# Gathering the token rows of eight experts ahead of the expert loop, with split token tiles stationary and the selections moving

## What was changed

The rows of all eight experts are gathered ahead of the loop into a new SBUF tile `xs_all` (128 x 8 x 640). For each of eight feature chunks, a chunk of the token tile is stationary and the selections of four experts (320 columns) move. The token tiles are now split into a high and a low part in fp32r (`fN_s`, laid over the third weight buffer of `w_s`), and `sel` is fp32r; each chunk is 8 matmuls, into two PSUM banks of four. ScalarE evicts one group of four experts and VectorE the other. Half tile 1 of the first pass stands behind the gather instead of ahead of it. In the loop TensorE has no gather; ScalarE and VectorE split the next expert's rows out of `xs_all` at half tile 32. The adapter reads `xs_all`. The final sum is written into `x_sb` instead of a tile of its own, and the late buffers are laid out anew in less space.

```diff
 COMBINE = 9
-COMB_BANKS = (4, 3, 7, 2)
+COMB_BANKS = (4, 7, 3, 2)
+GROUP = E // 2 * SLOTS
+XS_AT = 32
 TURN = 3
...
         raw = sb("raw", [P, RAW, HT])
-        sel = sb("sel", [P, NT, E * SLOTS])
+        sel = sb("sel", [P, NT, E * SLOTS], F32R)
+        xs_all = sb("xs_all", [P, NC, E * SLOTS])
         xs_s = [sb(f"xs_{n}", [P, NC, SLOTS], F32R) for n in ("hi", "lo")]
         hid_s = [sb(f"hid_{n}", [P, 2, 4, SLOTS], F32R) for n in ("hi", "lo")]
         shid_s = [sb(f"shid_{n}", [P, 4, TOK], F32R) for n in ("hi", "lo")]
         y_s = [sb(f"y_{n}", [SLOTS, 2, HALF], F32R) for n in ("hi", "lo")]
         ct_e = sb("ct_e", [SLOTS, TOK], F32R)
-        late = sb("late", [P, 9488])
+        late = sb("late", [P, 6736])
         late_part = part_of(late)
         fN = late_part(0, [NT, D])
-        a_sb = late_part(6992, [HALF], rows=SLOTS)
+        shid = late_part(0, [4, TOK])
+        hid = late_part(1024, [4, SLOTS])
+        a_sb = late_part(1344, [HALF], rows=SLOTS)
         fT = late_part(2048, [NC, TOK])
         combT = late_part(2048, [E, TOK], rows=SLOTS)
-        shid = late_part(4096, [4, TOK])
-        xs = late_part(7824, [NC, SLOTS])
-        hid = late_part(7504, [4, SLOTS])
-        wd_sb = late_part(5376, [NC, AR])
-        wub_sb = late_part(5632, [2, HALF], rows=AR + 1)
-        ga = late_part(6656, [SLOTS], rows=AR + 1)
-        gs = late_part(6736, [TOK], rows=AR + 1)
-        swub_sb = late_part(8464, [2, HALF], rows=AR + 1)
+        wd_sb = late_part(4096, [NC, AR])
+        wub_sb = late_part(4352, [2, HALF], rows=AR + 1)
+        swub_sb = late_part(5376, [2, HALF], rows=AR + 1)
+        ga = late_part(6400, [SLOTS], rows=AR + 1)
+        gs = late_part(6480, [TOK], rows=AR + 1)
+        fN_s = [w[:, 2, :].rearrange("p (t d) -> p t d", t=NT) for w in w_s]
         ps = stack.enter_context(nc.psum_tensor("ps", [P, 8, HALF], F32))
...
         wd_in, wub_in, swub_in = sem("wd_in"), sem("wub_in"), sem("swub_in")
+        fN_hi_done, fN_lo_done = sem("fN_hi_done"), sem("fN_lo_done")
         gather_ps, xs_hi_done, xs_ready = sem("gather_ps"), sem("xs_hi_done"), sem("xs_ready")
+        all_act, all_dve = sem("all_act"), sem("all_dve")
         adapt_ps, ga_ready, gs_ready = sem("adapt_ps"), sem("ga_ready"), sem("gs_ready")
...
                     sp.wait_ge(out_ready, 2 * t + a + 1)
-                    sp.dma_start(out_v[:, t, a * HALF:(a + 1) * HALF], out_sb[:, t, a * HALF:(a + 1) * HALF])\
+                    sp.dma_start(out_v[:, t, a * HALF:(a + 1) * HALF], x_sb[:, t, a * HALF:(a + 1) * HALF])\
                         .then_inc(out_stored, 16)
...
-            def gathered_hi(count):
-
-                act.wait_ge(gather_ps, count)
-                nc.scalar.activation(xs_s[0][:, :, :].rearrange("p (a c) s -> p a (c s)", a=2), ps[:, 0:2, 0:4 * SLOTS],
-                                     ACT.Copy).then_inc(xs_hi_done, 1)
-                nc.scalar.activation(xs.rearrange("p (a c) s -> p a (c s)", a=2), ps[:, 0:2, 0:4 * SLOTS], ACT.Copy)\
-                    .then_inc(xs_hi_done, 1)
+            def expert_rows_hi(e):
+
+                at = slice(e * SLOTS, (e + 1) * SLOTS) if isinstance(e, int) else bass.ds(e * SLOTS, SLOTS)
+                nc.scalar.activation(xs_s[0][:, :, :], xs_all[:, :, at], ACT.Copy).then_inc(xs_hi_done, 1)
...
                     nc.scalar.activation(ga[0:AR, :], ps[0:AR, 7, 0:SLOTS], ACT.Gelu).then_inc(ga_ready, 1)
+                if n == XS_AT and not (isinstance(e, int) and e == E - 1):
+                    expert_rows_hi(e + 1)
                 if n == 5:
...
             layernorm_drain(2, 1.0, fT)
+            act.wait_ge(ln_h_ready[2], NT)
+            nc.scalar.activation(fN_s[0], fN, ACT.Copy).then_inc(fN_hi_done, 1)
             act.wait_ge(lnT_act[2], NT)
...
             nc.scalar.activation(gs[0:AR, :], ps[0:AR, 7, 0:TOK], ACT.Gelu).then_inc(gs_ready, 1)
+            for c in range(NC):
+                act.wait_ge(gather_ps, c + 1)
+                nc.scalar.activation(xs_all[:, c, 0:GROUP], ps[:, 2 * (c % 2), 0:GROUP], ACT.Copy).then_inc(all_act, 1)
+            act.wait_ge(all_act, NC)
+            expert_rows_hi(0)
             half(0, 2)
-            gathered_hi(1)
             act.wait_ge(norm_lo, NT)
...
                 rows_hi(e + 2)
-                gathered_hi(e + 2)
             for n in range(AHEAD, NHALF):
...
-            def gathered_lo(count):
-                dve.wait_ge(xs_hi_done, 2 * count)
-                nc.vector.tensor_tensor(xs_s[1][:, :, :].rearrange("p (a c) s -> p a (c s)", a=2), ps[:, 0:2, 0:4 * SLOTS],
-                                        xs_s[0][:, :, :].bitcast(F32).rearrange("p (a c) s -> p a (c s)", a=2), ALU.subtract)\
+            def expert_rows_lo(e):
+                dve.wait_ge(xs_hi_done, e + 1)
+                at = slice(e * SLOTS, (e + 1) * SLOTS) if isinstance(e, int) else bass.ds(e * SLOTS, SLOTS)
+                nc.vector.tensor_tensor(xs_s[1][:, :, :], xs_all[:, :, at], xs_s[0][:, :, :].bitcast(F32), ALU.subtract)\
                     .then_inc(xs_ready, 1)
...
                                             ALU.subtract).then_inc(shid_ready, 1)
+                if n == XS_AT and not (isinstance(e, int) and e == E - 1):
+                    expert_rows_lo(e + 1)
                 if n == COMBINE + 2:
...
             layernorm_drain(2, 1.0, fT)
+            dve.wait_ge(fN_hi_done, 1)
+            nc.vector.tensor_tensor(fN_s[1], fN, fN_s[0].bitcast(F32), ALU.subtract).then_inc(fN_lo_done, 1)
             dve.wait_ge(norm_hi, NT)
...
             half(0, 1)
-            half(0, 2)
...
                                                in1=tok_w1[:, t, :], op0=ALU.mult, op1=ALU.add)
-            gathered_lo(1)
+            for c in range(NC):
+                dve.wait_ge(gather_ps, c + 1)
+                nc.vector.tensor_copy(xs_all[:, c, GROUP:2 * GROUP], ps[:, 2 * (c % 2) + 1, 0:GROUP]).then_inc(all_dve, 1)
+            expert_rows_lo(0)
+            half(0, 2)
             dve.wait_ge(combT_ready, 4)
...
                 rows_lo(e + 2)
-                gathered_lo(e + 2)
             for n in range(AHEAD, NHALF):
...
                 dve.wait_ge(comb_ps, 4 * E + r + 1)
-                nc.vector.scalar_tensor_tensor(out=out_sb[:, t, a * HALF:(a + 1) * HALF], in0=ps[:, S_BANKS[r], :],
+                nc.vector.scalar_tensor_tensor(out=x_sb[:, t, a * HALF:(a + 1) * HALF], in0=ps[:, S_BANKS[r], :],
                                                scalar=tok_w_e[:, t:t + 1], in1=x_sb[:, t, a * HALF:(a + 1) * HALF],
...
-            def gather(e):
-
-                for c in range(NC):
-                    for t in range(NT):
-                        last = mm(ps[:, c // 4, (c % 4) * SLOTS:(c % 4 + 1) * SLOTS], fN[:, t, c * P:(c + 1) * P],
-                                  sel[:, t, bass.ds(e * SLOTS, SLOTS)], start=(t == 0), stop=(t == NT - 1))
+            def gather(c):
+
+                if c >= 2:
+                    pe.wait_ge(all_act, c - 1)
+                    pe.wait_ge(all_dve, c - 1)
+                for t in range(NT):
+                    for part in range(2):
+                        for g in range(2):
+                            last = mm(ps[:, 2 * (c % 2) + g, 0:GROUP], fN_s[part][:, t, c * P:(c + 1) * P],
+                                      sel[:, t, g * GROUP:(g + 1) * GROUP],
+                                      start=(t == 0 and part == 0), stop=(t == NT - 1 and part == 1))
                 last.then_inc(gather_ps, 1)
...
                 for c in range(NC):
-                    last = mm(ps[0:AR, 7, 0:SLOTS], wd_sb[:, c, :], xs[:, c, :], start=(c == 0), stop=(c == NC - 1))
+                    last = mm(ps[0:AR, 7, 0:SLOTS], wd_sb[:, c, :], xs_all[:, c, bass.ds(e * SLOTS, SLOTS)],
+                              start=(c == 0), stop=(c == NC - 1))
                 last.then_inc(adapt_ps, 1)
...
             mm(ps[:, 2, n:2 * n], upperb[:, :], onehotb[:, 1, :], start=False, stop=True).then_inc(pos_ps, 1)
+            pe.wait_ge(sel_ready, NT)
+            pe.wait_ge(fN_lo_done, 1)
+            for c in range(NC):
+                gather(c)
             half(0, 1)
-            pe.wait_ge(sel_ready, NT)
-            gather(0)
             pe.wait_ge(gs_ready, 1)
+            pe.wait_ge(all_act, NC)
+            pe.wait_ge(all_dve, NC)
             for e in range(E):
                 for t in range(NT):
                     at = (e % 2) * TOK + t * P
                     last = turn(ps[0:SLOTS, COMB_BANKS[e // 2], at:at + P],
-                                sel[:, t, e * SLOTS:(e + 1) * SLOTS], ident)
+                                sel[:, t, e * SLOTS:(e + 1) * SLOTS].bitcast(F32), ident)
                 if e % 2:
...
                 pe.wait_ge(sh_added, 4 * e + 5)
-                gather(e + 1)
                 for n in range(2):
```

(1 more changed line is left out.)

## The computation

```python
x = x + _L0_xattn_ref(_layernorm(x), ctx_2048, mask)      # one shared context, 25088 rows of 1024
x = x + _L0_attn_ref(_layernorm(x), Wqa, Wqb, Wkva, Wkvb, Wout)
x = x + _L0_ffn_ref(_layernorm(x), ...)                   # D = 1024, 256 tokens, 8 experts, top 2

cap = int(T * 1.25 / E)                                   # 40 rows for each expert and choice
for k in range(2):
    e = top_i[:, k]; w = top_p[:, k]
    pos = position of the token among those of expert e
    keep = pos < cap
    buf[e, pos] = xt * keep                               # the gather: rows of the tokens
    h = gelu(buf @ w1[e] + b1[e])                         # 1024 -> 4096
    y = h @ w2[e] + b2[e] + gelu(buf @ wd[e]) @ wu[e]     # 4096 -> 1024, and an adapter of rank 32
    out = out + y[e, pos] * keep * w
sh = gelu(xt @ sw1 + sb1) @ sw2 + sb2 + gelu(xt @ swd) @ swu
out = out + 0.2 * sh
```

## The kernel as it stood

| what | value |
|---|---|
| median of 3 runs | 1296.62 us (1292.83 to 1297.69) |
| span of the profiled execution | 1293.2 us |
| TensorE matmuls busy | 1246.4 us, 96% |
| VectorE busy | 891.3 us, 69% |
| ScalarE busy | 753.7 us, 58% |
| TensorE's share of the chain that ended last | 95% |
| HBM read | 328.24 MB, 255 GB/s over the span |
| mean granted TensorE clock | 0.981 |

### One profiled run, no edit

One profiled execution on the slowest core, in us unless ns is written; L12 is line 12 of the kernel. 1 busy time (PEld: TensorE's weight loads), 2 busy tenths in 40 slices (PEclk: granted clock), 3 DMA queues, 4 the chain that ended last, 5 costly groups with the idle time before them and its releaser, 6 DMA issues.

```text
span 1293.2 us, 16564 instructions
## 1 busy us (share of the span) xinstructions
PE 1246.4 (96%) x6064; PEld 871.1 (67%) x6064; DVE 891.3 (69%) x865; ACT 753.7 (58%) x848; POOL 0.2 (0%) x4
## 2 busy tenths in 40 slices
PE   5988999979999999999999999999999999999998
PEld 3436577767667866686677668667766776677665
DVE  4213244464987498859866985888598759876984
ACT  1100333344776477657757783877577667756772
POOL 0000000000000000000000000000000000000000
PEclk9997999979999899999999999999999999999999
DMA  7506000243999499869987996899599969977990
GB/s 267 212 1 260 1 1 1 66 143 121 354 356 348 176 344 372 286 243 355 358 291 258 358 361 231 300 348 371 189 348 362 329 213 349 373 277 259 352 332 33
DMA packets 140667, 329.70 MB, mean 255 GB/s; under 512 B 15458, under 2 KB 34229, under 8 KB 139870
## 3 DMA queue, kind: packets, MB, share of 16 engines
q1 hardware_dynamic: 140638, 329.30, 71.0%
HBM read 328.24 MB, written 1.05 MB: 255 GB/s over the span
## 4 chain that ended last, share of the span: by engine, by line
PE 95%; DVE 2%; ACT 1%; DMA 1%; issue 1%; SPq 0%; ACTq 0%; DVEq 0%
PE ps L1128 18%; PE ps L1121 18%; PE ps L1132 9%; PE ps L1123 9%; PE ps L1138 7%; PE ps L1153 7%; PE ps L1060 3%; PE ps L1080 2%; PE ps L954 2%; PE ps L925 2%; PE ps L1161 1%; PE ps L1032 1%; PE ps L1092 1%; PE ps L1176 1%; PE ps L1000 1%; PE ps L1017 1%
## 5 line engine op out<-in xcount | busy, mean ns | idle before, releaser
L761 DVE TENSOR_TENSOR w_lo<-raw,w_hi 128x2048 fp32r<-128x2048 f32 x288 | 654.6, 2289 | 181.7 <-ACT w_hi L492 181.4
L492 ACT ACTIVATE w_hi<-raw 128x2048 fp32r<-128x2048 f32 x288 | 551.2, 1918 | 142.2 <-PE ps L1153 56.7
L1121 PE MATMUL ps<-w_hi,xs_hi 128*80 128x512 f32 x512 | 202.1, 395 | 1.7 <-DVE w_lo L761 1.2
L1121 PE MATMUL ps<-w_hi,xs_lo 128*80 128x512 f32 x512 | 200.7, 392 | 0.0
L1128 PE MATMUL ps<-w_hi,hid_hi 128*80 128x512 f32 x512 | 162.6, 399 | 0.0
L1128 PE MATMUL ps<-w_hi,hid_lo 128*80 128x512 f32 x512 | 159.7, 393 | 0.0
L1132 PE MATMUL ps<-w_lo,hid_hi 128*80 128x512 f32 x512 | 139.0, 393 | 0.0
L1123 PE MATMUL ps<-w_lo,xs_hi 128*80 128x512 f32 x512 | 138.4, 391 | 0.0
L1121 PEld LDWEIGHTS ps<-w_hi,xs_hi 128*80 128x80 f32 x512 | 75.6, 148 | 46.1 <-DVE w_lo L761 2.0
L1132 PEld LDWEIGHTS ps<-w_lo,hid_hi 128*80 128x80 f32 x512 | 75.7, 148 | 42.6
L1128 PEld LDWEIGHTS ps<-w_hi,hid_lo 128*80 128x80 f32 x512 | 75.7, 148 | 42.4
(11 more groups left out here) (223 smaller groups left out, 1255.3 us busy)
## 6 DMA issues: line engine op xcount, KB each, us to landing
raw<-in_L_ffn_w_dram SPq DMA_DIRECT2D x256, 1024.0 KB, 5.4
raw<-in_L_ffn_sw_dram SPq DMA_DIRECT2D x32, 1024.0 KB, 6.9
ring<-in_L_attn_Wout_dram SPq DMA_DIRECT2D x4, 2048.0 KB, 15.1
ring<-in_ctx_dram SPq DMA_DIRECT2D x2, 2048.0 KB, 9.2
ring<-in_L_attn_Wkvb_dram SPq DMA_DIRECT2D x1, 4096.0 KB, 25.0
ring<-in_L_attn_Wqb_dram SPq DMA_DIRECT2D x1, 3072.0 KB, 17.1
arena<-in_L_attn_Wkva_dram SPq DMA_DIRECT2D x1, 1280.0 KB, 16.1
x_sb<-in_x_dram SPq DMA_DIRECT2D x1, 1024.0 KB, 5.5
```

The lines of the kernel that those rows point to most:

```text
L492: nc.scalar.activation(w_s[0][:, n % SPLIT, :], raw[:, n % RAW, :], ACT.Copy).then_inc(w_hi_done, 1)
L761: nc.vector.tensor_tensor(w_s[1][:, n % SPLIT, :], raw[:, n % RAW, :], w_s[0][:, n % SPLIT, :].bitcast(F32), ALU.subtract).then_inc(w_lo_d ...
L1121: mm(to, xs_s[part][:, 4 * x + c, :], hi[:, c, :], start=(x == 0 and c == 0 and part == 0), stop=False)
```

## Expected

The prediction took TensorE to bound the kernel where the change acts. From 1296.6 us it took 25.0 us for seven gathers and added 7.7 us ahead of the loop: 1279.3 us, predicted as 1279 us, range 1273 to 1287 us.

## On the chip

The edit saved 1.1% of the run time.

The changed kernel takes 1279.88 us (median of 4 runs, 1277.9 to 1280.15) against 1296.55 us of the kernel before beside it (1292.83 to 1297.69). The ratio is 0.9885, with a 95% interval of 0.9869 to 0.9902; the difference of the medians is 16.7 us. The forecast was 1279 us.

What follows compares the result with a forecast made beforehand.

Steps and rivals of the forecast that it cites:

- 3.57 us for a gather at each turn of the loop, seven times, 25.0 us: At the turn between experts: each gather takes 3.57 us of TensorE's time; taking out seven saves 25.0 us.
- A start every 0.149 us with 320 columns, 9.5 us for the 64 matmuls: New gather ahead of the loop: 320 columns take about 0.149 us, between 256 at 0.122 and 512 at 0.230; 9.5 us together.
- 1.8 us of waiting for the selections: Ahead of the new gather: TensorE waits from 302.96 us to about 304.8 us, until both selection tiles stand, 1.8 us.
- 7.7 us ahead of the loop in all: Cost ahead of the loop: 1.8 us waiting plus 9.5 us new gather less 3.6 us old first gather, 7.7 us.
- Room on the other engines and in the weight stream: In the loop: ScalarE and VectorE busy under 80%; an expert's weights take about 123 us at 0.87 of the DMA engines.
- The strongest counter-argument: In the loop: gather's 3.57 us were refill time for six weight buffers, nothing saved, 1304 us; slower had chance 0.03.
- the sum: Whole kernel: 1296.6 us less 25.0 us in the loop plus 7.7 us ahead of it, 1279.3 us.

## Looking back

### Why the prediction was right

The main cause: TensorE, the engine that sets the end, no longer gathers in the loop, and gathers ahead of it in a form that takes a third of the time (9.4 us against 28.8 us for all eight experts at 2.4 GHz). One pass of the loop fell from 122.07 us to 118.50 us, 3.57 us for each of seven gathers, 25.0 us in all, and the one large gather ahead of the loop cost 8.7 us more than what it took the place of. With the old form in the same place nothing is gained: 1295.12 us against 1295.47 us of the kernel before beside it. The forecast was 1279 us, within 1273 to 1287 us; 1279.88 us were measured.

- **3.57 us for a gather at each turn of the loop, seven times, 25.0 us.** Right. The pass shortened by exactly that, and with seven such gathers put back (results unused) and all else of the change kept, a pass took 122.01 us and the kernel 1303.2 us, against 1293.1 us for the kernel before beside it. The change alone had been 1.2% below the kernel before; with them it was 0.7% above.
- **A start every 0.149 us with 320 columns, 9.5 us for the 64 matmuls.** The rate was right at 2.4 GHz: 9.40 us when TensorE did not stand idle before them, 9.63 us with its wait filled by other matmuls. In the changed kernel the term was mis-sized: 11.19 us, since its first part, 304.35 to 308.0 us, ran at 1.2 GHz. With the wait filled the clock stayed at 2.4 GHz and the 1.6 us came back.
- **1.8 us of waiting for the selections.** Measured 1.9 us. What the forecast did not say is that idle time of that length also costs clock behind it.
- **7.7 us ahead of the loop in all.** Measured 8.7 us: 1.9 us of waiting, 11.2 us for the new gather, less 3.6 us for the old one, less about 0.7 us. Of that, 0.58 us is a wait for the split of the first expert's rows, which TensorE no longer has: half tile 1 of the weights now stands behind the gather and covers the split.
- **Room on the other engines and in the weight stream.** Right. A pass that is 3.57 us shorter ran with a DMA share of 0.89 instead of 0.88, and TensorE was busy through all of it. The strongest counter-argument, that the gather had been time to refill the weight buffers (1304 us), did not come true.
- **What the forecast left out: the clock within the loop.** The profiled execution before lost 3.2 us at one turn, where the gather ran partly at 1.2 GHz; with the old gather put back two turns of seven did. The changed kernel lost nothing at the turns but 1.6 us in its last pass, and 0.8 us in its last sum and store, both to a low clock. The stretch in the last pass is in the profiles of all six edits of the changed kernel too, and not in the one of the kernel before; why is open. These, and 0.5 us by which the changed kernel was earlier before the change acts at all, about cancel the 1.0 us that were missed ahead of the loop, and the span fell by 17.5 us where the sum had 17.3 us. So part of the closeness is chance.

The forecast did not say which part of the change pays. With all else of the change kept, all eight gathers ahead of the loop with the old narrow matmuls (f32, 80 columns moving) and the wait filled took 28.8 us, and the kernel 1295.12 us, ratio to the kernel before 0.9994 (0.9975 to 1.0012): moving the work brings nothing. The gain is that 64 matmuls of 320 columns, at 0.147 us each, do what 256 of 80 columns did at 0.112 us each. Whether few wide matmuls would pay as much without the split was not tried. Two rows speak against it. With 512 columns moving over 80 stationary ones, the f32 matmuls of the adapter's last product are 0.47 us apart (4 listed in 1.87 us, two for each f32 matmul), the fp32r ones of the experts 0.23 us (8 in 1.84 us). If a listed f32 matmul costs twice as much at 320 columns as well, 64 x 2 x 0.147 = 19 us is the estimate for the unsplit wide gather, halfway between the 28.8 us of the narrow one and the 9.4 us of the split one.

The order of half tile 1 and the gather matters little. Half tile 1 behind the gather looked like a loss of 1.9 us and was none: with it ahead of the gather, TensorE waited for half tile 2 instead and ran 6.5 us at the low clock, and the first turn came 1.5 us later by the trace. The medians of the two orders cannot be told apart.

### What to carry to other kernels

Work on the engine that sets the end is worth what it costs there, wherever it stands; ask first whether it can be done with fewer, wider instructions, and only then where. A stationary 128 x 128 tile that moves 80 columns (0.112 us) costs nearly the price of one that moves 256 in fp32r (0.120 us), so collecting the narrow operands of several loop passes into one wide one pays even where the precision then needs two parts. When a change opens a short wait on TensorE, price the wait and the stretch behind it at half the clock, above all where what follows is narrow.

### What the runs showed of the hardware that was not expected

- Idle time of 1.9 us ahead of the gather lowered the granted clock from 2.4 to 1.2 GHz for what followed; filled with matmuls, the same 1.9 us did not. With 320 columns moving it was back within the gather, at 308.0 us after a start at 304.35 us; with 80 columns moving it stayed low through all 54.6 us, in f32 and in split fp32r alike, and came back only within the shared expert's half tile, which moves 256. The same 256 narrow matmuls behind a busy engine ran at 2.4 GHz from end to end, in 28.8 us.
- The Trainium skill, TensorE: Matmul & The Clock Gate, section Back-to-back issue gap, gives N / 1.2 GHz as the isolated gap at the low clock, by estimate 267 ns for 320 columns. The changed kernel agrees, with two matmuls in 0.53 us. For 80 columns the same estimate is 67 ns, and 213 ns were measured, so there the moving columns are not what sets the pace. At 2.4 GHz the same 80 columns go every 0.07 us over a stationary tile of 32 columns and every 0.112 us over one of 128.
- The narrow gather at the turn of the loop had a fall of the clock in one of seven turns of the kernel before and in two of seven with it put back; the profiles of the six kernels without it, seven turns each, show none at a turn. What decides in which turn it falls stays open.
- An f32 matmul is listed as two loads and two matmuls. With 512 columns moving each of the two took twice as long as one in fp32r (0.47 and 0.23 us); with 80 columns moving over a 128 x 128 tile each took as long as one in fp32r (0.213 us at 1.2 GHz).
